# The two parts of a mean row, taken behind the copies of the last two weight pairs of a composition

**Profiler page.** One profiled execution on the slowest core, in us unless ns is written; L12 is line 12 of the kernel. 1 busy time (PEld: TensorE's weight loads), 2 busy tenths in 40 slices (PEclk: granted clock), 3 DMA queues, 4 the chain that ended last, 5 costly groups with the idle time before them and its releaser, 6 DMA issues.

```text
span 971.3 us, 21328 instructions
## 1 busy us (share of the span) xinstructions
PE 953.5 (98%) x8421; PEld 819.2 (84%) x8421; DVE 667.8 (69%) x1466; ACT 613.0 (63%) x1392; POOL 480.2 (49%) x381
## 2 busy tenths in 40 slices
PE   7989999999999999999999999999999999999998
PEld 4668888888888988888888888888898869998987
DVE  7696767667776868677677768686452766676545
ACT  4777777676786777776867867777735345444220
POOL 3446465367816564774646277733427224006443
PEclk9999999999999999999999999999999999999999
DMA  6111000002010000021000002001048696720001
GB/s 208 53 38 45 3 16 2 18 1 88 1 45 17 2 1 18 1 88 45 18 2 1 19 1 88 1 2 49 2 96 200 145 185 133 177 60 1 22 23 44
DMA packets 71582, 47.56 MB, mean 49 GB/s; under 512 B 44511, under 2 KB 68159, under 8 KB 71487
## 3 DMA queue, kind: packets, MB, share of 16 engines
q1 hardware_dynamic: 71487, 46.27, 18.5%
HBM read 44.16 MB, written 2.10 MB: 48 GB/s over the span
## 4 chain that ended last, share of the span: by engine, by line
PE 90%; DVE 6%; ACT 2%; issue 1%; DMA 0%; POOL 0%; SPq 0%; POOLq 0%; ACTq 0%; DVEq 0%
PE F L1441 21%; PE F L1595 17%; PE A L1441 16%; PE A L1768 5%; PE A L1775 5%; PE A L1540 4%; PE A L1933 4%; PE A L1557 2%; PE F L1455 2%; PE A L1498 2%; PE A L1455 2%; PE F L1434 1%; PE A L1434 1%; PE A L1531 1%; PE A L1514 1%; DVE smax L694 1%
## 5 line engine op out<-in xcount | busy, mean ns | idle before, releaser
L1441 PE MATMUL F<-xt,w 128*128 128x512 f32 x864 | 217.8, 400 | 0.2 <-ACT scratch L1195 0.2
L462 POOL TENSOR_TENSOR ht<-scratch,ht 128x512 fp32r<-128x512 f32 x128 | 176.2, 1398 | 38.4 <-ACT ht L1198 36.8
L1441 PEld LDWEIGHTS F<-xt,w 128*128 128x128 f32 x864 | 157.7, 188 | 38.3 <-issue 3.0
L1595 PE MATMUL F<-w,ht 128*128 128x256 f32 x1536 | 189.3, 282 | 0.0
L1595 PEld LDWEIGHTS F<-w,ht 128*128 128x128 f32 x1536 | 182.9, 188 | 5.3 <-issue 4.6
L450 POOL TENSOR_TENSOR rstd<-var,minus_half 128x4 f32<-128x4 f32 x32 | 37.6, 1175 | 179.8 <-DVE var L598 179.4
L1195 ACT ACTIVATE scratch<-F,b_now 128x512 f32<-128x512 f32 x128 | 87.6, 684 | 36.6 <-POOL ht L462 19.6
L1441 PE MATMUL A<-wa,xt 128*128 128x512 f32 x372 | 89.8, 397 | 0.0
L457 POOL TENSOR_TENSOR x<-x,vec_f 128x1024 f32<-128x1024 f32 x16 | 38.0, 2372 | 93.0 <-DVE scratch L618 93.0
L1198 ACT ACTIVATE ht<-scratch 128x512 fp32r<-128x512 f32 x128 | 81.0, 633 | 4.1
L1441 PEld LDWEIGHTS A<-wa,xt 128*128 128x128 f32 x372 | 69.0, 188 | 15.9 <-issue 0.2
(11 more groups left out here) (259 smaller groups left out, 2041.7 us busy)
## 6 DMA issues: line engine op xcount, KB each, us to landing
raw_f<-in_L_attn_W_dram SPq DMA_DIRECT2D x8, 1024.0 KB, 5.9
scratch<-in_L_ffn_fc_B_dram SPq DMA_DIRECT2D x32, 256.0 KB, 4.6
scratch<-in_L_ffn_fc_A_dram SPq DMA_DIRECT2D x32, 256.0 KB, 3.9
raw_f<-in_L_ffn_fc_A_dram SPq DMA_DIRECT2D x32, 64.0 KB, 3.4
scratch<-in_x_dram SPq DMA_DIRECT2D x1, 2048.0 KB, 10.5
raw_f<-in_L_ffn_fc_B_dram SPq DMA_DIRECT2D x32, 64.0 KB, 3.2
x<-in_x_dram SPq DMA_DIRECT2D x3, 512.0 KB, 7.4
out_dram<-x SPq DMA_DIRECT2D x3, 512.0 KB, 2.9
```

Source lines behind the costliest of these rows:

```text
L462: pool.tensor_tensor(ht[:, 1, m, :], hf[:, m % 2, :], ht[:, 0, m, :].bitcast(F32), ALU.subtract).then_inc(h_lo, 1)
L1441: last = pe.matmul(out, lhs(a, c), rhs(b, c), start=clear and k == 0, stop=k == len(total) - 1, skip_group_check=not clear)
L1595: last = pe.matmul(F[:, t % 2, 0:D], ht[:, a, c, P * t:P * t + P], w2[:, b, c, :], start=k == 0, stop=k == len(passes) - 1)
```

**Starting point.**

| what | value |
|---|---|
| time, median of 3 | 972.21 us (971.94 to 974.06) |
| time of the profiled execution | 972.99 us |
| its span | 971.3 us |
| PE busy | 953.5 us (98%) |
| PEld busy | 819.2 us (84%) |
| DVE busy | 667.8 us (69%) |
| ACT busy | 613.0 us (63%) |
| POOL busy | 480.2 us (49%) |
| chain that ended last | PE 90%, DVE 6%, ACT 2%, issue 1% |

**Computes.**

```python
mask = j_idx % n_q == i_idx
sim = jnp.where(mask[None, None, :, :], sim, max_neg)
attn = jax.nn.softmax(sim, axis=-1)
out = jnp.einsum('bhij,bhjd->bhid', attn, v)
...
vals, idx = jax.lax.top_k(logits, TOP_K)          # TOP_K = 32 of 64
w = jax.nn.softmax(vals / TEMPERATURE)
A_sel = A[idx]
B_sel = B[idx]
return jnp.einsum('k,kir,kro->io', w, A_sel, B_sel)
```

**Patch.** On ScalarE the copy of the mean row's high part moves from ahead of `pair_hi` of pairs 14 and 15 to behind them. On VectorE `mean_rows_lo` moves from ahead of the last `pairs_lo` of the first composition into it, behind `norm_var` (there `f == 0 and count == 2` holds for the last call alone). TensorE's list is not changed.

```diff
@@ in pairs_lo, VectorE
                 norm_var(q, p)
                 if f == 1 and count == 2:
                     f_xt_lo_part(0)
+                if f == 0 and count == 2:
+                    mean_rows_lo()
                 if count > 2:
                     pair_lo(f, first + 2, 4)
                 norm_scale(q, p, range(2), False)
@@ VectorE's list
             for q in range(ITEMS):
-                if q == ITEMS - 1:
-                    mean_rows_lo()
                 pairs_lo(0, 4 * q + 2, 4 if q < ITEMS - 1 else 2, q, q)
@@ ScalarE's list
             with act.Fori(0, ITEMS - 1) as i:
                 for j in range(4):
                     pair_hi(0, 4 * i + 2 + j, 2 + j)
+            for kk in (PAIRS - 2, PAIRS - 1):
+                pair_hi(0, kk, kk % 4)
             act.wait_ge(mean_zero, 2)
             act.wait_ge(mean_psum, 1)
             act.activation(mean_row[0][0:B, :], F[0:B, 0, 0:D], ACT.Copy).then_inc(mean_row_hi, 1)
-            for kk in (PAIRS - 2, PAIRS - 1):
-                pair_hi(0, kk, kk % 4)
             act.wait_ge(pair_done, PAIRS)
```

**After the run.** Change in run time: -0.28%.

| | before | after |
|---|---|---|
| time, median of 16 executions each | 971.45 us | 968.82 us (967.66 to 969.89) |
| ratio, 95% interval | | 0.9972 (0.9964 to 0.998) |
| time of the profiled execution | 972.99 us | 968.16 us |
| its span | 971.3 us | 966.4 us |
| PE idle from 780 to 812 us | 1.79 us | 0.06 us |

The kernel is 2.6 us faster, and the interval, which spans 1.9 to 3.5 us, leaves no doubt of the direction.

What follows compares the result with a forecast made beforehand. The prediction took TensorE to bound the kernel through the compositions, except for a wait around pair 14. About 2.0 us of gaps and 1.4 of low clock made a 3.3 us gain, giving 968.9 us, range 967.7 to 970.4.

Steps and rivals of the forecast that it cites:

- The way of the copies: ScalarE and VectorE, pairs 14 and 15: pair 14's copies start about 0.15 us after 791.7, before TensorE needs them.
- The matmuls of pairs 14 and 15: TensorE after the transposes: both pairs follow without a gap, 796.07 + 2 x 3.04 = 802.15 us, against 805.49 before.
- The low clock: TensorE behind the gap at pair 14: granted clock 0.62 before the change; removing it gains about 1.4 us.
- The base: Whole kernel: the time before the change, 972.21 us, from which the gain of 3.3 us was taken.
- Behind the stretch: After pairs 14 and 15: TensorE stays the bound, so nothing seen takes the 3.3 us gain back.

Runs made afterwards that it cites:

- the added gap: The whole change plus a TensorE wait, before pair 14's matmuls, for pair 15's low parts; against the kernel before: 971.08 us, ratio 0.9994.

**Why the direction and the time came out, and which term was mis-sized.**

**The main cause.** ScalarE and VectorE each copied their part of the mean row ahead of the copies of pair 14, and the product that they copy (the mean product) is made on TensorE only behind pair 13. So pair 14's copies waited for something that they do not need, and TensorE then stood 1.55 + 0.19 us waiting for them. The stretch from pair 13's first matmul to the first cross product took 12.29 us before, with the clock full, and 10.03 us after the change. That is 2.26 us, of which 1.74 is idle time and the other 0.52 lies in starting the matmuls again twice: with one gap of 1.74 us put back in front of them, the 24 matmuls of pairs 14 and 15 took 5.88 us at full clock, 0.26 more than the 5.62 without a gap. Four further kernels show that it is this wait. With the product made early on TensorE and the copies left in their old places the gap was gone as well (968.1 us, ratio 0.9957). With ScalarE's or VectorE's half of the change alone the time stayed at 970.9 and 971.1 us, no clear difference from the 971.1 us of the kernel before beside them. With the whole change and a wait of 1.74 us put back on TensorE the kernel took 971.1 us.

**The way of the copies: right.** The prediction had ScalarE beginning pair 14 just behind pair 12, with the high parts at 793.4 us, the low ones at 794.9, pair 15's at 797.9 and the mean row's low part at 799.7. Put on the clock of the trace before (0.97 us later than that of after), they came at 793.35, 794.74, 797.75 and 799.35 us.

**The matmuls of pairs 14 and 15: 0.5 us too long.** The prediction laid two profile rows of 3.04 us, one for each pair's 12 matmuls, behind the end of pair 15's transposes. But such rows overlap with what is ahead of them: pair 14's matmuls start 0.20 us behind the start of the transposes, and the 24 matmuls took 5.62 us and not 6.08. The stretch came out at 10.03 us, not 10.5, so between the two first traces, of which that of before had the low clock, it gave 3.80 us and not 3.3.

**The low clock: the step that was mis-sized.** The prediction counted "1.4 of low clock" as part of the gain, as if the clock fell behind the gap each time. Its size where it occurs is nearly right: 1.54 us (13.83 against 12.29 us). But a second profile of the unchanged kernel had the same gap with the clock at full speed behind it. It is a cost of some executions, so its part in the median is smaller. The median moved 2.63 us, which fits 2.26 us of gap and a part of the 1.54 us; the interval of 1.9 to 3.5 us leaves out 3.8 but does not tell 2.63 from 3.3, and how often the clock falls here was not measured. The Trainium skill ("TensorE: Matmul & The Clock Gate", section "What's actually happening") names two levels, 1.2 and 2.4 GHz, and says that the same kernel can meet a different number of slow matmuls at its start from run to run. The traces agree on the levels, with 0.50 and 1.00 over whole windows of 1 us; and they show the difference from run to run in the middle of a kernel too, with 6.49 against 4.94 us for the same 20 matmuls.

**The base.** The prediction subtracted from 972.21 us, the median of 3 executions; that of 16 is 971.45. So that 968.9 met 968.82 us so closely was luck: a base too high by 0.76 us and a gain too large by 0.67 us cancelled. Inside that gain two errors of size went opposite ways as well, matmuls counted 0.5 us too long and a low clock counted each time.

**Behind the stretch: right.** The prediction had nothing behind the stretch that takes the gain back. TensorE was busy for 48.00 of the 48 us from 812 to 860, as before, and from the first cross product to the end it took 165.6 us against 165.8.

**What to carry to other kernels.**

When a small copy of a late result stands in an in-order list ahead of work on the critical path, look at what ends the wait in front of the copy, not at its length: 0.37 us of copying held pair 14 back by about 4 us. Move it on every engine that has such a copy, or make its source earlier; with one engine moved, the wait stands on the other. And when a trace shows a low clock behind a gap, take the gap as certain and the clock as a second term that needs a second trace, before it is added to a gain smaller than the spread of the times.

**What the runs showed of the hardware that was not expected.**

A gap of the same length was followed by a fall to 0.5 in one execution and by none in another, of the same kernel, in both kernels that were profiled twice. What decides it was not found: in the two profiles of the kernel before, TensorE's rows in the last 10 us up to the gap have the same lengths within 0.01 us.

Low clock also turns up at another place: in the second profile of the kernel before, early in the execution, where its first profile had 1.00 (windows of the second profile, then of the first):

```profile
8.00:12.00 4.00, 1.70 (x8) 1.09 (x7) 3.89 (x9) 0.63 (x1) 0.56 (x3) 0.81 0.88 256
12.00:16.00 4.00, 3.99 (x16) 2.41 (x15) 3.31 (x9) 2.51 (x5) 0.00 (x0) 0.76 0.87 266
```

```profile
8.00:12.00 4.00, 2.92 (x15) 1.17 (x12) 3.44 (x8) 1.62 (x4) 1.10 (x3) 1.00 0.74 220
12.00:16.00 4.00, 3.54 (x15) 2.93 (x16) 3.96 (x21) 2.18 (x5) 0.00 (x0) 1.00 0.87 248
```

The second profile of the added gap had 0.81 and 0.77 in the same two windows, its first 1.00 in both.

Of the 29 executions of the kernel before, the 18 with a mean clock of 0.999 or more had a median of 970.77 us, the other 11 one of 972.71. After the change 12 of 16 were in the upper group with 968.36 us, and the other 4, at 0.997, had 969.50; the place of their low clock was not seen. In the upper groups the change is worth 970.77 - 968.36 = 2.41 us, close to the 2.26 us of the stretch. Whether the change makes low clock rarer is not shown by 11 of 29 against 4 of 16.
